# Layer 0's softmax in five pieces between the tiles of the scoring, and scores of two tiles per product and sum

### Which function is being tuned?

```python
att = (q[edge_dst] * key_e).sum(-1) * rel_pri[edge_type] / jnp.sqrt(jnp.float32(dk))
seg = edge_dst * r + edge_type
amax = jax.ops.segment_max(att, seg, num_segments=S)
ex = jnp.exp(att - amax[seg])
denom = jax.ops.segment_sum(ex, seg, num_segments=S)
w = ex / denom[seg]
hsum = jax.ops.segment_sum(w[:, :, None] * val_e, seg, num_segments=S)
```

### What does the change do?

Scoring and softmax become one stage, `edge_weights`. The edges are split into 5 pieces of 44 ticks (one tick is 4 tiles, that is two visits), each laid out as 128 rows of 704 edges. The softmax of piece q is a generator of 43 steps; VectorE runs one step after each tick of piece q + 1's scoring. The last piece's steps run alone after the last tick. Since a segment can cross pieces, rows carry the running maximum and sum from piece to piece, and a factor is applied to pieces 0 to 3 at the very end. Product and sum now take a visit (two tiles, 512 elements) in one instruction each, and sums are written straight into `att`. All loops are unrolled. The work space of the softmax lies in `xs`, which `sum_messages` therefore loads again from `x`.

```diff
+NQ = 5
+PI = NI // NQ
+PL = LV // NQ // GR
+PT = PI * (SLOTS // GS)
+NTICK = NI * (SLOTS // GS)
+STEPS, LAG = 43, 2
+def piecewise(piece):
+    for q in range(NQ):
+        for _ in range((PT if q == 0 else 0) + (LAG if q == 0 else PT - STEPS)):
+            yield
+        yield from piece(q)
 # SyncE
+                def hand_over(q):
+                    for n in range(2):
+                        t = 2 * q + n
+                        sp.wait_ge(tr_out, t + 1)
+                        sp.dma_start(dr["att"].rearrange("h (t c p) -> t c h p", c=PC, p=P)[t], stage[:, n]).then_inc(att_put, 16)
+                    sp.wait_ge(att_put, 32 * (q + 1))
+                    for h in range(H):
+                        sp.dma_start(w[h * GR:(h + 1) * GR, q * PL:(q + 1) * PL],
+                                     dr["att"][h, q * GR * PL:(q + 1) * GR * PL].rearrange("(g s) -> g s", s=PL)).then_inc(a_in, 16)
...
+                for n in range(NTICK):
+                    i, g = divmod(n, SLOTS // GS)
+                    for k in range(g * GS, (g + 1) * GS):
+                        sp.wait_ge(got[k], 16 * (i + 1))
+                    o = dr["val"].rearrange("(i k p) d -> i p k d", k=GS, p=P)[n]
+                    sp.dma_start(o, rows[:, g * GS:(g + 1) * GS, D:2 * D]).then_inc(kept[g], 16)
+                    if n % PT == PT - 1:
+                        flags(n // PT)
+                    if n >= PT and n % PT == 1:
+                        hand_over(n // PT - 1)
+                hand_over(NQ - 1)
+                sp.wait_ge(w_done, NQ)
+                store(NQ - 1)
+                for q in range(NQ - 1):
+                    sp.wait_ge(fixed, q + 1)
+                    store(q)
 # VectorE
-                    for k in range(SLOTS):
-                            ins = nc.vector.tensor_tensor(prod[:, k % 4], rows[:, k, 0:D], psD[:, k % 4, 0:D], ALU.mult)
...
-                                reduce_(k - 1)
...
-                    nc.vector.tensor_copy(att[:, :, ts(i, SLOTS)], sc[:].rearrange("p k h -> p h k")).then_inc(sc_kept, 1)
+                def pair(V):
...
+                    tt(prod[:, b:b + 2], rows[:, k:k + 2, 0:D], psD[:, b:b + 2, 0:D], ALU.mult).then_inc(prod_done, 1)
+                    if V:
+                        reduce_(V - 1)
...
+                    def phase_steps(phase):
+                        put(phase, 1)
+                        forward(phase, 0)
+                        yield
...
+                        forward(phase, 4)
+                        rows_of(phase, 0)
+                        yield
...
+                        total_after(phase, 0)
+                        total_before(phase, 1)
+                        choose(phase, 0)
+                        yield
...
+                    step(nc.vector.reciprocal(sel[:], sel[:]))
+                    yield
+                    tt(a, a, sel[:], ALU.mult).then_inc(w_done, 1)
+                    yield
+                steps = piecewise(piece)
+                for n in range(LAST):
+                    if n < NTICK:
+                        pair(2 * n)
+                        pair(2 * n + 1)
...
+                    next(steps)
...
+                for r in range(R - 1):
+                    dve.wait_ge(fix_hot, r + 1)
+                    for q in range(NQ - 1):
...
+                            stt(out=loss[:, q], in0=hot_q, scalar=cutd[:, q, r:r + 1], in1=loss[:, q], op0=ALU.mult, op1=ALU.add).then_inc(lost, 1)
+                for q in range(NQ - 1):
...
+                    stt(out=loss[:, q], in0=loss[:, q], scalar=-1.0, in1=sf[:, q * PL:(q + 1) * PL], op0=ALU.mult, op1=ALU.mult).then_inc(lost, 1)
+                for q in range(NQ - 1):
...
+                    stt(out=wq, in0=loss[:, q], scalar=1.0, in1=wq, op0=ALU.add, op1=ALU.mult).then_inc(fixed, 1)
 # sum_messages, ScalarE's queue
+                for g in range(XG):
+                    lo, hi = g * (NB - 1) // XG, (g + 1) * (NB - 1) // XG
+                    act.dma_start(xs[:, lo:hi], x[lo * P:hi * P].rearrange("(b p) d -> p b d", p=P)).then_inc(x_back, 16)
```

More of the change, by code:

```diff
@@ L28 @@
 BIG = 1e30
+FAR = 2.0 ** 100
 SB = 51
@@ L949, with edge_weights @@
 NI = NC // SLOTS
[L952 to L958, removed]
+NQ = 5
+PI = NI // NQ
+PL = LV // NQ // GR
+PC = NC // NQ // 2
+PT = PI * (SLOTS // GS)
+NTICK = NI * (SLOTS // GS)
+STEPS, LAG = 43, 2
+PB = R // 2
+ROWS = GR + 1
+assert NI % NQ == 0 and PC <= P and STEPS <= PT and R % 2 == 0
+def piecewise(piece):
[3 more added lines that the diff above has]
+        yield from piece(q)
+def edge_weights(nc, c, dr, v, table, index, node, width, node_in, early, room):
+    LAST = PT * NQ + LAG + STEPS
     with Stage(nc) as tmp:
         def sb(name, shape, dt=F32):
-            return tmp.enter_context(nc.sbuf_tensor(f"{name}{L}", shape, dt))
+            return tmp.enter_context(nc.sbuf_tensor(name, shape, dt))
         def sem(name):
-            return tmp.sem(f"{name}{L}")
+            return tmp.sem(name)
         rows = sb("rows", [P, SLOTS, width])
@@ new lines, in edge_weights @@
+        rest = early[:, H * NC + 2 * H * P:EARLY_ROOM]
+        HL = PL // 2
+        mk = rest[:, 0:2 * HL].bitcast(BF16).rearrange("p (n s) -> p n s", n=2)
+        la, pf = rest[:, 2 * HL:3 * HL].bitcast(BF16), rest[:, 3 * HL:4 * HL].bitcast(BF16)
+        place = room[:].rearrange("p b d -> p (b d)")
+        w = place[:, 0:SL]
+        rel = place[:, SL:SL + SL // 2].bitcast(BF16)
+        sf = place[:, SL + SL // 2:2 * SL].bitcast(BF16)
+        x = place[:, 2 * SL:2 * SL + R * PL].rearrange("p (r s) -> p r s", r=R)
@@ new lines, in edge_weights @@
+        fi = place[:, 2 * SL + R * PL:2 * SL + R * PL + HL].bitcast(BF16)
+        spread = prod[0:PB].rearrange("r k d -> r (k d)").rearrange("r (b q h g) -> r b q h g", b=2, q=NQ - 1, h=H)
+        eq = sb("s_eq", [P, 3, PL], BF16)
+        sel = sb("s_sel", [P, PL])
+        farof = sb("s_farof", [P, R])
+        edge = sb("s_edge", [P, 2, 2, PB])
+        back = sb("s_back", [P, 2, 2, PB])
+        shut = sb("s_shut", [P, 2, PB])
+        flag = sb("s_flag", [PB, 2, H, ROWS])
+        ROW = 2 * SL + R * PL + HL
@@ new lines, in edge_weights @@
+        row = place[0:PB, ROW:ROW + 4 * H * ROWS].rearrange("r (b k h g) -> r b k h g", b=2, k=2, h=H)
+        ranf = sb("s_ran", [PB, 2, 2 * H * ROWS + 2])
+        ran = ranf[:, :, 0:2 * H * ROWS].rearrange("r b (k h g) -> r b k h g", k=2, h=H)
+        entry = sb("s_entry", [PB, 2, H, GR])
+        seat = sb("s_seat", [PB, 2, H, ROWS])
+        opened = sb("s_opened", [PB, 2, H, ROWS])
+        shutrow = sb("s_shutrow", [1, P])
+        whole = sb("s_whole", [PB, NQ, H])
+        rowopen = sb("s_rowopen", [P, NQ])
@@ new lines, in edge_weights @@
+        top = sb("s_top", [PB, 2, NQ + 1, H])
+        sums = sb("s_sums", [PB, 2, NQ + 1, H])
+        into = sb("s_into", [PB, 2, NQ, H])
+        first = sb("s_first", [PB, 2, NQ, H])
+        fall = sb("s_fall", [PB, 2, H])
+        keepf = sb("s_keepf", [PB, 2, NQ, H])
+        part = sb("s_part", [PB, 2, H])
+        cut = sb("s_cut", [P, NQ - 1, R])
+        cutd = sb("s_cutd", [P, NQ - 1, R])
+        psB = tmp.enter_context(nc.psum_tensor("psB", [P, 2, 512], F32))
+        psD = tmp.enter_context(nc.psum_tensor("psD", [P, 4, 512], F32))
@@ new lines, in edge_weights @@
+        flag_edge, flag_turn, below, fall_set, open_set, open_ret, open_in, w_done, flags_free = map(sem, (
+            "sm_fedge", "sm_fturn", "sm_below", "sm_fallset", "sm_open", "sm_openret", "sm_openin", "sm_w", "sm_ffree"))
+        entry_set = sem("sm_entry")
+        cut_set, cut_ret, away, fixed, st = map(sem, ("fx_cut", "fx_ret", "sm_away", "fx_done", "sm_steps"))
+        far_fix, fix_hot, lost = map(sem, ("fx_far", "fx_hot", "fx_lost"))
+        fixeq = rows[:].rearrange("p k d -> p (k d)").bitcast(BF16)[:, 0:(R - 1) * (NQ - 1) * PL].rearrange("p (r s) -> p r s", r=R - 1)
@@ L996, in _ @@
             def _(sp):
-                for s in kept:
[L998 to L1012, removed]
+                def of_piece(name, q):
+                    return dr[name][q * GR * PL:(q + 1) * GR * PL].rearrange("(g s) -> g s", s=PL)
@@ new lines, in _, with flags @@
+                for q in range(NQ):
+                    for h in range(H):
+                        sp.dma_start(rel[h * GR:(h + 1) * GR, q * PL:(q + 1) * PL], of_piece("rel", q)).then_inc(r_in, 16)
+                def flags(q):
+                    if q:
+                        sp.wait_ge(flags_free, q)
+                    for h in range(H):
+                        sp.dma_start(fi[h * GR:(h + 1) * GR], of_piece("first", q)).then_inc(f_in, 16)
+                        sp.dma_start(la[h * GR:(h + 1) * GR], of_piece("last", q)).then_inc(f_in, 16)
@@ new lines, in store @@
+                def store(q):
+                    for h in range(H):
+                        sp.dma_start(dr["w0"][h, q * GR * PL:(q + 1) * GR * PL].rearrange("(g s) -> g s", s=PL),
```

(270 more changed lines are left out.)

424 lines of the change are left out of this document (205 added, 219 removed).

### What does the profiler show before the change?

The page is one execution under the profiler, slowest core; times in us unless marked ns, Lnnn a source line. Parts: engine busy times, 40 slices in busy tenths (PEclk is TensorE's granted clock), DMA queues, the critical chain, the costliest instruction groups (busy, mean ns, idle before and its releaser), DMA issues. The chain is left out here.

```text
span 4387.3 us, 55853 instructions
## 1 busy us (share of the span) xinstructions
PE 2568.4 (59%) x10274; PEld 1712.0 (39%) x10275; DVE 2860.5 (65%) x5832; ACT 1665.0 (38%) x4286; POOL 2294.9 (52%) x2361
## 2 busy tenths in 40 slices
PE   0399956666667672000188886776366665656652
PEld 0255534433334341000166665554244444444432
DVE  4544445555555555999888886665466666666657
ACT  2244423333333332222066664543334343343443
POOL 4222267777777771000044444443777777777751
PEclk9999977677777775555599998998677677777776
DMA  6366699999999994000277774111666666666642
GB/s 201 119 254 267 250 321 312 318 310 315 316 314 316 316 313 146 0 0 0 70 229 228 229 229 121 34 34 28 171 189 194 186 195 189 190 194 186 192 146 89
DMA packets 597485, 846.02 MB, mean 193 GB/s; under 512 B 157139, under 2 KB 491871, under 8 KB 590517
## 3 DMA queue, kind: packets, MB, share of 16 engines
q0 software_dynamic: 128272, 451.36, 32.2%
q1 hardware_dynamic: 462656, 386.90, 28.4%
q10 hardware_dynamic: 6430, 6.43, 0.5%
HBM read 554.41 MB, written 291.24 MB: 193 GB/s over the span
## 5 line engine op out<-in xcount | busy, mean ns | idle before, releaser
L1922 POOL DMA_INDIRECT g_rows<-x1t,srci x880 | 847.8, 963 | 287.1 <-issue 256.8
L991 POOL DMA_INDIRECT rows<-kv,kvi x880 | 832.0, 945 | 286.5 <-issue 251.9
L1037 PE MATMUL psD<-qs,hot 128*128 x1760 | 695.3, 521 | 265.7 <-DVE prod L1078 195.3
L1078 DVE TENSOR_TENSOR prod<-rows,psD 128x256 f32<-128x256 f32 x880 | 366.5, 417 | 476.3 <-DMA rows<-kv,kvi 321.3
L2076 PE MATMUL g_psM<-g_rows,g_hot 128*128 128x264 f32 x1760 | 578.6, 484 | 76.4 <-DVE g_rows L2194 69.4
L1329 POOL TENSOR_TENSOR wv<-vrows,wgt 128x1024 f32<-128x1024 f32 x110 | 209.8, 1907 | 778.9 <-DVE vhot L1447 778.1
L1037 PEld LDWEIGHTS psD<-qs,hot 128*128 128x128 f32 x1760 | 380.4, 250 | 527.6 <-issue 287.1
L1424 PE MATMUL psM<-wv,vhot 128*128 128x260 f32 x1760 | 430.7, 393 | 77.6 <-DVE run L1443 64.6
L1057 ACT ACTIVATE off<-psB,npiota 128x256 f32<-128x256 f32 x440 | 207.3, 471 | 682.0 <-PE psB L1028 679.5
L2076 PEld LDWEIGHTS g_psM<-g_rows,g_hot 128*128 128x128 f32 x1760 | 394.6, 236 | 172.2 <-issue 94.4
L1424 PEld LDWEIGHTS psM<-wv,vhot 128*128 128x128 f32 x1760 | 322.2, 190 | 186.0 <-DVE run L1443 137.9
(11 more groups left out here) (411 smaller groups left out, 4436.3 us busy)
## 6 DMA issues: line engine op xcount, KB each, us to landing
val_v<-rows SPq DMA_DIRECT2D x220, 512.0 KB, 5.8
vrows<-val_v SPq DMA_DIRECT2D x220, 512.0 KB
sums_v<-g_run SPq DMA_DIRECT2D x110, 528.0 KB, 3.7
g_drow<-drow_v SPq DMA_DIRECT2D x55, 512.0 KB
rows<-kv,kvi POOLq DMA_INDIRECT x880, 4.9
g_rows<-x1t,srci POOLq DMA_INDIRECT x880
g_ndt<-nodeb SPq DMA_DIRECT2D x440, 6.0 KB
hs<-hsort SPq DMA_DIRECT2D x51, 130.0 KB, 2.1
```

The lines of the kernel that those rows point to most:

```text
L991: nc.gpsimd.indirect_dma_start(out=rows[:, k], out_offset=None, in_=table, in_offset=bass.IndirectOffsetOnAxis(ap=index[:, i * SLOTS + k:i ...
L1037: nc.tensor.matmul(psD[:, k % 4, 0:cols], hot[:, t % 2, j * P:(j + 1) * P], node[:, ds(blk[t], 1)].rearrange("p o d -> p (o d)"), start=Tr ...
L1078: ins = nc.vector.tensor_tensor(prod[:, k % 4], rows[:, k, 0:D], psD[:, k % 4, 0:D], ALU.mult)
L1922: nc.gpsimd.indirect_dma_start(out=rows[:, i % NBUF, k, 0:ROW1], out_offset=None, in_=dr["x1t"], in_offset=bass.IndirectOffsetOnAxis(ap=v[ ...
```

### What were the times without the change?

| what | value |
| --- | --- |
| time, median of three | 4385.39 us (4383.79 to 4385.77) |
| the profiled execution's own time | 4389.06 us |
| its span in the trace | 4387.3 us |
| scoring, read from the timeline | about 580 to 1680 us |
| from the last score to the first message work | about 1680 to 2150 us |
| busy share of the whole span, PE / DVE / ACT / POOL | 59% / 65% / 38% / 52% |

### What was expected?

The prediction took the DMA's 5.0 us a tick to bound the scoring, with VectorE a second limit at 5.1. Softmax behind the scoring -310 us and scoring +75 gave about -235 us: 4150 us, 4075 to 4260 in 8 of 10 cases.

### Faster or slower?

The edit saved 4.6% of the run time.

The changed kernel takes 4182.79 us (median of 8 runs) against 4385.24 us: a ratio of 0.9537, 95% interval 0.9527 to 0.9548, 202 us less. The forecast was 4150 us, in a range of 4075 to 4260 us.

A forecast was written before the change was run, and what follows sets the result against it.

The forecast's parts named there:

- Four fifths of the softmax into VectorE's idle time: Scoring: four fifths of some 470 us of softmax move into VectorE's waits for gathered rows, at 2.3 us a tick.
- The tail behind the scoring: Between scoring and message sums: last piece, turning and waits, correction and stores, x load leave 160 us in place of 470.
- loading x again: Behind the scoring: the second load of x delays the first weights, perhaps 10 us.
- Two-tile instructions: Scoring on VectorE: 512 elements in 0.69 us lower its scoring work from 3.3 to about 2.8 us a tick.
- The tick of 5.4 us: Scoring: each of the 176 ticks that carry a softmax step takes 5.4 us, +75 us over the scoring.
- second limit: Scoring: VectorE's work of 5.1 us a tick is as much as the DMA's 5.0, so it also bounds.
- the ring of slots: Scoring: steps of 4 to 5 us (row ends, reciprocal) stall the 16 slots for gathered rows now and then.
- The way to the other side: Scoring: long steps hold slots, gathers come late, TensorE cools; tick 6.8 us, +317 us, 4392 us; slower given 0.04.

### Why was the prediction right, and where it was not?

**The main cause.** The kernel became 202 us faster because four of the five pieces of softmax left the path: from the last gather to the first message product 512.5 us became 192.1, 320 us less. The scoring gave 110 us of it back, since it took that much longer under the interleaved steps. With all pieces put back behind the scoring, and nothing else changed, the kernel took 4494 us, so the interleaving is worth 309 us against its own serial form. The 110 us come from where operands lie: a gather that starts while VectorE runs an instruction of 704 elements with two SBUF inputs ends late by about what is left of that instruction. In the changed kernel's trace between 800 and 1640 us gathers that start so make up 94.1 of the 95.3 us by which gathers grew.

**Four fifths of the softmax into VectorE's idle time.** Right. The tail behind the scoring was forecast to lose 310 us and lost 320. The last piece took 108 us from the last score to its last weight (100, and 15 for turning and waits, were forecast), the correction 29 us (35 with stores), and from its end to the first message product 43 us passed where 28.5 us had passed before. For these 15 us, 10 were forecast for loading x again; the trace shows that load and the stores of the corrected pieces beside the loads of the weights, and how they share the 15 us was not tried.

**Two-tile instructions.** The size was right (680 ns for 512 elements, 690 forecast), and with 4 x (0.414 + 0.412) against 2 x (0.680 + 0.680) us about 0.6 us a tick was saved on VectorE. It buys nothing: with one tile per instruction the changed kernel took 4184.1 us against 4182.8, since VectorE does not bound the tick.

**The tick of 5.4 us.** This is the step that failed, in size and in mechanism. The forecast named the DMA's 5.0 us for four gathers as the limit of the scoring, took VectorE as a second limit and let long steps stall the ring of slots: +75 us. Measured are 5.6 us a tick and +110 us. The ring does not stall: of GpSimd's idle time between 800 and 1600 us 15 us are put down to a slot's store, 8 before. What grew is the gather, 945 to 1103 ns, which with the 0.3 us between gathers gives 4 x 1.41 = 5.6 us. With the pieces deferred it was 948 ns. With one idle scan added to each of 176 ticks of that deferred form the kernel took 4491 us when one scan input lay in PSUM and 4619 us when both lay in SBUF, for equally long scans. With the flags of the interleaved scans in PSUM the changed kernel took 4129 us, 53 less. That the forecast had a slower scoring at all, and within 35 us, was luck: its reason did not occur, and the one that did was not in it.

The profile before had signs of this beside its DMA share of 96%: GpSimd's gathers stand back to back at 945 ns plus 0.3 us, and the second layer's gathers, of rows half as long, keep nearly the same pace at a DMA share of only 0.67. Before the change, 3100 to 4200 us, stretch and group:

```profile
3100.00:4200.00 1100.00, 664.38 (x3090) 493.19 (x3091) 700.06 (x1712) 436.06 (x1292) 824.75 (x857) 0.73 0.67 187
L1922 POOL DMA_INDIRECT g_rows<-x1t,srci x857 | 825.7, 963 | 261.1 <-issue 250.1 <-PE g_psM L2076 11.0
```

At both shares a gather costs GpSimd about 1.25 us, and four of them are the 5.0 us tick. How much faster the DMA engines alone would let the scoring run, no run shows.

The Trainium skill, "SBUF — State Buffer", section "Who interferes with whom", says that a VectorE instruction with two SBUF inputs contends with a GpSimd instruction that reads SBUF, and one with at most one SBUF input outside the two-port modes does not. The gathers take their row numbers from a tile in SBUF, and the two added-scan kernels agree, 1124 against 945 ns a gather. The same section reports a probe in which `tensor_tensor` did not stall DMAs, and infers as the reason that it takes only the read side of the ports, while making a DMA's descriptors needs the write side. Here the scans did stall the gathers, and of 16 gathers of the changed kernel that start under a `tensor_tensor` of 704 elements with two SBUF inputs 15 grew, by 5.4 us in all; for this kernel the measurement decides.

**The way to the other side** (long steps keep slots from being freed, gathers come late, TensorE cools, a tick takes 6.8 us) did not happen as told: between 800 and 1600 us VectorE waited 7.8 us for TensorE, whose granted clock was 0.70 against 0.72 before, and only 15 us of GpSimd's idle time are put down to a slot. VectorE does delay the gathers, but through the operands it reads, and that cost 110 us where the way assumed 317.

### What carries over to other kernels?

When work is moved under another engine's gathers, look at what its instructions read, not only at how long they last: idle time of VectorE is not free while GpSimd sets the pace. Put one operand of the long instructions into PSUM, or keep those with two SBUF inputs for stretches without gathers. And when the instructions of an engine that issues DMAs stand back to back with a constant gap, test that engine as a limit even beside a DMA share of 96%.

### What did the runs show of the hardware?

- A gather of 128 rows of 2 KB occupies GpSimd 945 ns and is followed by 0.30 us. Started at least 0.04 us into a VectorE scan of 1.62 us with two SBUF inputs, it takes longer by what is left of the scan less 0.19 us (147 of 147 gathers to 0.02 us). One that starts 0.1 us before the scan is not held (0.94 us), and none that starts under a scan with one input in PSUM is (182 gathers, +0.002 us on the mean).
- The same holds in the changed kernel for elementwise instructions of 704 elements with two SBUF inputs: 72 of 78 gathers that start under one grew, by 32 us in all, and of 198 that start under a score's product or sum or the reciprocal none did.
- The scan itself is not slowed by gathers: 1616 ns with both inputs in SBUF, 1613 ns with one in PSUM.
- TensorE's granted clock in the scoring was 0.67 to 0.72 of full speed with the change and 0.73 to 0.75 before (1000 to 1400 us), between its two levels. In the softmax behind the scoring it was 0.50, the level of 1.2 GHz, in both. In the message sums it was 0.99, the level of 2.4 GHz, in both, although the pause before them was shorter by 320 us; the whole rest took 3 us more.
